# Cross attention: softmax denominators added on GpSimd over key tiles, value bias moved to y

## The diff under test

`sums` for each key tile is gone. GpSimd adds the four key tiles of each head into `acc` (12 additions of 128 x 512 per group, each as soon as its exponential is there), and TensorE multiplies `acc` by the ones once per group, at the place of the last of the four `sums`. Exponentials that reuse a probability tile now also wait for the addition that reads it. The value bias is no longer added by GpSimd to v: VectorE copies the projected values straight into `v`, and the bias is added to y in the two instructions that split y into its high and low parts. To make room for `acc`, the residual is held in a ring of two tiles in place of four, with its loads and stores spread over groups 1 and 2 and its bias additions placed between the additions of probabilities.

```diff
-        res = a.sb("res", [P, TT, DIM])
+        res = a.sb("res", [P, RES_RING, DIM])
+        acc = a.sb("acc", [P, GROUP, SEQ])
...
-                        if g == 2:
-                            if not first:
-                                for t in range(TT):
-                                    store(b - 1, t)
-                            load_res(b)
+                        if g == 1 and not first:
+                            store(b - 1, 0)
+                            load_res(b - 1, 2)
+                            store(b - 1, 1)
+                            load_res(b - 1, 3)
+                        if g == 2:
+                            if not first:
+                                store(b - 1, 2)
+                                store(b - 1, 3)
+                            load_res(b, 0)
+                            load_res(b, 1)
...
+                def add_probs(b, g, kt):
+                    t = GROUPS * b + g
+                    for h in range(GROUP):
+                        n = GROUP * kt + h
+                        pool.wait_ge(s["exp_made"], STEPS * t + n + 1)
+                        if kt == 1:
+                            at_least(pool, s["summed"], t)
+                            first_part = prob[:, h, :]
                         else:
+                            pool.wait_ge(s["added"], ADDS * t + n - 2 * GROUP + 1)
+                            first_part = acc[:, h, :]
+                        pool.tensor_tensor(acc[:, h, :], first_part, prob[:, n % P_RING, :], ALU.add).then_inc(s["added"], 1)
...
                 def batch(b, first, last):
-                    keep_v(b)
-                    if not last:
-                        norm(b + 1)
-                    res_bias(b)
+                    for g in range(GROUPS):
+                        if g == 2 and not first:
+                            res_bias(b - 1, 3)
+                        add_probs(b, g, 1)
+                        if g == 1 and not last:
+                            norm(b + 1)
+                        if g == 3:
+                            res_bias(b, 0)
+                            res_bias(b, 1)
+                        add_probs(b, g, 2)
+                        if g == 1 and not first:
+                            res_bias(b - 1, 2)
+                        add_probs(b, g, 3)
...
-                def sums(b, g, kt):
+                def sums(b, g):
+                    pe.wait_ge(s["added"], ADDS * (t + 1))
+                    at_least(pe, s["y_made"], t)
                     for h in range(GROUP):
-                        mm = pe.matmul(p_sum[h * HEAD:(h + 1) * HEAD, :], ones[:, :], prob[:, (GROUP * kt + h) % P_RING, :],
-                                       start=(kt == 0), stop=(kt == TT - 1))
+                        mm = pe.matmul(p_sum[h * HEAD:(h + 1) * HEAD, :], ones[:, :], acc[:, h, :], start=True, stop=True)
...
-                        k_steps(5)
-                        sums(b, g, 0)
-                        k_steps(6, 7)
+                        k_steps(5, 6, 7)
...
                         k_steps(9)
-                        sums(b, g, 1)
                         q_next(2)
...
                         k_steps(14)
-                        sums(b, g, 2)
                         q_next(7)
...
                         q_next(15)
-                        sums(b, g, 3)
+                        sums(b, g)
...
-                    act.activation(yh[:, g, :], y[:, g % Y_RING, :], ACT.Copy).then_inc(s["yh_made"], 1)
+                    act.activation(yh[:, g, :], y[:, g % Y_RING, :], ACT.Identity, bias=bv_c[:, g:g + 1]).then_inc(s["yh_made"], 1)
...
+                    if n < P_RING:
+                        at_least(act, s["added"], ADDS * (t - 1) + n + GROUP + 1)
+                    elif n < P_RING + GROUP:
+                        act.wait_ge(s["added"], ADDS * t + n - P_RING + 1)
...
-                    dve.tensor_tensor(yl[:, g, :], y[:, g % Y_RING, :], yh[:, g, :].bitcast(F32), ALU.subtract).then_inc(s["yl_made"], 1)
+                    dve.scalar_tensor_tensor(out=yl[:, g, :], in0=y[:, g % Y_RING, :], scalar=bv_c[:, g:g + 1], in1=yh[:, g, :].bitcast(F32),
+                                             op0=ALU.add, op1=ALU.subtract).then_inc(s["yl_made"], 1)
...
-                    dve.tensor_copy(v_next[:, t, :], p_work[:, place[0], :]).then_inc(work_read[place[0]], 1)
+                    dve.tensor_copy(v[:, t, :], p_work[:, place[0], :]).then_inc(work_read[place[0]], 1)
```

More of the change, by code:

```diff
@@ L1070, in cross_attention @@
         Y_RING = 2
+        RES_RING = 2
+        ADDS = (TT - 1) * GROUP
         P_RING = 2 * GROUP
@@ L1091, in cross_attention @@
         m_int = a.sb("m_int", [P, SEQ], I32)
-        m01 = a.sb("m01", [P, SEQ])
         m_any = a.sb("m_any", [P, 1])
@@ L1099, in cross_attention @@
         bk_c = a.sb("bk_c", [P, GROUPS])
-        bv_b = a.sb("bv_b", [P, DIM])
+        bv_c = a.sb("bv_c", [P, GROUPS])
         bo_b = a.sb("bo_b", [P, DIM])
@@ L1113, in cross_attention @@
         p_work = a.ps("p_work", [P, 2, SEQ])
-        names = ("const_made stacks_set w_hi w_lo b_loaded x_loaded c_loaded m_loaded res_loaded res_stored res_ready "
+        names = ("const_made stacks_set w_hi w_lo b_loaded x_loaded c_loaded m_loaded res_ready "
                  "m_flag m_max m_scaled m_made scale_made ln_stats ln_aggr ln_veps ln_rstd ln_done xh_made ch_made "
-                 "q_hi q_lo k_hi v_kept key_scores query_scores exp_made max_made max_turned max_kept "
+                 "q_hi q_lo k_hi added summed key_scores query_scores exp_made max_made max_turned max_kept "
                  "pv_done recip_made y_made yh_made yl_made").split()
@@ L1120, in cross_attention @@
         w_loaded = [a.sem(f"w_loaded{i}") for i in range(4)]
+        res_loaded = [a.sem(f"res_loaded{i}") for i in range(RES_RING)]
+        res_stored = [a.sem(f"res_stored{i}") for i in range(RES_RING)]
         bias_placed = [a.sem(f"bias_placed{i}") for i in range(SLOTS)]
@@ L1129, in cross_attention @@
         ks_raw = ks[:, :, :, :].bitcast(F32)
-        staged = [v[:, :, :], res[:, :, :], prob[:, 0:GROUP, :], prob[:, GROUP:P_RING, :]]
+        m01 = m_int[:, :].bitcast(F32)
+        staged = [v[:, :, :], acc[:, :, :], prob[:, 0:GROUP, :], prob[:, GROUP:P_RING, :]]
         x1_v, ctx_v, x2_v = (t.rearrange("b (t p) d -> b p t d", p=P) for t in (x1, ctx, x2))
@@ L1216, in stack_fills, with res_fills @@
             return 2 * b + c // SLOTS + 1
+        def res_fills(b, t):
+            return TT // RES_RING * b + t // RES_RING
         def before(b, g):
@@ L1276, in place_max, with load_res @@
                         .then_inc(max_placed[slot], DMA)
-                def load_res(b):
-                    at_least(sp, s["res_stored"], DMA * TT * b)
-                    sp.dma_start(res[:, :, :], element(x1_v, b)).then_inc(s["res_loaded"], DMA)
+                def load_res(b, t):
+                    at_least(sp, res_stored[t % RES_RING], DMA * res_fills(b, t))
+                    sp.dma_start(res[:, t % RES_RING, :], token_tile(x1_v, b, t)).then_inc(res_loaded[t % RES_RING], DMA)
                 def store(b, t):
                     taken(sp, use_out(b, t))
-                    sp.dma_start(token_tile(x2_v, b, t), res[:, t, :]).then_inc(s["res_stored"], DMA)
+                    sp.dma_start(token_tile(x2_v, b, t), res[:, t % RES_RING, :]).then_inc(res_stored[t % RES_RING], DMA)
                 load_mask(0)
-                for col, src in ((bq_c, bq), (bk_c, bk)):
+                for col, src in ((bq_c, bq), (bk_c, bk), (bv_c, bv)):
                     with nc.allow_non_contiguous_dma(reason="a bias column"):
                         sp.dma_start(col[:, :], src.rearrange("(g p) -> p g", p=P)).then_inc(s["b_loaded"], DMA)
-                for b_b, src in ((bv_b, bv), (bo_b, bo)):
-                    sp.dma_start(b_b[:, :], src.rearrange("(o d) -> o d", o=1).to_broadcast([P, DIM])).then_inc(s["b_loaded"], DMA)
+                sp.dma_start(bo_b[:, :], bo.rearrange("(o d) -> o d", o=1).to_broadcast([P, DIM])).then_inc(s["b_loaded"], DMA)
                 load_w(2)
@@ L1309, in batch @@
                                 sp.dma_start(rows[:, :, :], element(x1_v, b + 1)).then_inc(s["x_loaded"], DMA)
-                                sp.wait_ge(s["v_kept"], TT * (b + 1))
+                                filled(sp, use_next(b, C_TURNS[-1]))
                                 sp.dma_start(v_next[:, :, :], element(ctx_v, b + 1)).then_inc(s["c_loaded"], DMA)
+                        if g == 1 and not first:
[3 more added lines that the diff above has]
+                            load_res(b - 1, 3)
                         if g == 2:
                             if not first:
-                                for t in range(TT):
-                                    store(b - 1, t)
-                            load_res(b)
+                                store(b - 1, 2)
+                                store(b - 1, 3)
```

(61 more changed lines are left out.)

## The program it belongs to

```python
qh = proj(q, Wq, bq); kh = proj(k, Wk, bk); vh = proj(v, Wv, bv)   # 16 heads of 32
scores = einsum('bhqd,bhkd->bhqk', qh, kh) / sqrt(32)
scores = where(mask == 0, -1e9, scores)
probs = softmax(scores, axis=-1)          # exp(s - max) / sum over keys of exp(s - max)
ctx = einsum('bhqk,bhkd->bhqd', probs, vh)
return merge(ctx) @ Wo + bo               # and the layer adds x
```

## Baseline

| what | value |
|---|---|
| median of 3 runs | 3208.98 us (3208.28 to 3211.84) |
| profiled execution, span | 3220.9 us |
| PE busy | 2698.7 us (84%) |
| DVE busy | 1877.6 us (58%) |
| ACT busy | 1228.9 us (38%) |
| POOL busy | 452.2 us (14%) |
| `values`, L1477: p_out matmuls, x1024 | 147.0 us busy |
| `sums`, L1483: p_sum matmuls, x1024 | 151.8 us busy |

### One profiled run, no edit

How to read it: one execution, slowest core, us unless ns; L and a number is a source line. 1 busy time by engine, 2 the same in 40 slices (tenths; PEclk the granted TensorE clock), 3 DMA queues, 4 the chain that set the end, 5 groups by cost and what they waited for, 6 DMA issues and landing times. The chain is left out here.

```text
span 3220.9 us, 42946 instructions
## 1 busy us (share of the span) xinstructions
PE 2698.7 (84%) x15280; PEld 1720.5 (53%) x15280; DVE 1877.6 (58%) x2685; ACT 1228.9 (38%) x2120; POOL 452.2 (14%) x592
## 2 busy tenths in 40 slices
PE   7785959596886959586899999899998969999999
PEld 5454536363554535354445545455454437888887
DVE  6573636465563737355767777777777734334332
ACT  4342414242342415222455554555555422222221
POOL 1131312122131313131010010100101000000000
PEclk8897979798998979797999999999999969999999
DMA  3110201111111101013111111111111131100000
GB/s 101 34 30 21 57 20 41 40 40 34 39 32 35 40 20 47 20 34 111 45 52 48 47 43 43 61 54 46 43 46 43 40 114 53 43 27 26 26 31 22
DMA packets 62486, 140.93 MB, mean 44 GB/s; under 512 B 9112, under 2 KB 10136, under 8 KB 57240
## 3 DMA queue, kind: packets, MB, share of 16 engines
q1 hardware_dynamic: 62352, 138.97, 14.2%
HBM read 71.05 MB, written 25.17 MB: 30 GB/s over the span
## 5 line engine op out<-in xcount | busy, mean ns | idle before, releaser
L1800 DVE TENSOR_REDUCE xa_negmax<-xa_p_query 128x1 f32<-128x512 f32 x512 | 343.4, 688 | 180.5 <-PE xa_p_query L1460 174.4
L1645 ACT ACTIVATE xa_prob<-xa_p_key,xa_m_scale 128x512 f32<-128x512 f32 x512 | 335.6, 686 | 205.5 <-PE xa_p_key L1446 200.1
L469 PE MATMUL sa_p_key<-sa_qs,sa_ks 97*128 97x256 f32 (+2 forms) x512 | 151.5, 388 | 284.1 <-DMA sa_qs<-sa_negmax_t 274.2
L899 DVE TENSOR_REDUCE sa_negmax<-sa_p_query 128x1 f32<-128x384 f32 (+3 forms) x384 | 227.7, 597 | 198.9 <-PE sa_p_query L488 196.8
L469 PEld LDWEIGHTS sa_p_key<-sa_qs,sa_ks 97*128 97x128 f32 x512 | 84.0, 194 | 372.8 <-issue 276.4
L1446 PE MATMUL xa_p_key<-xa_qs,xa_ks 98*128 98x512 f32 x512 | 214.8, 451 | 48.0 <-ACT xa_prob L1645 45.4
L1460 PE MATMUL xa_p_query<-xa_ks,xa_qs 97*128 97x512 f32 x512 | 228.6, 451 | 31.3 <-DVE xa_negmax L1800 27.8
L871 DVE TENSOR_TENSOR sa_ks<-sa_ka,sa_ks 32x512 fp32r<-32x512 f32 x128 | 90.5, 707 | 267.1 <-ACT sa_ks L726 265.1
L755 ACT ACTIVATE sa_prob_even<-sa_p_key 128x512 f32<-128x512 f32 x192 | 103.1, 589 | 330.3 <-PE sa_p_key L469 330.3
L487 PE MATMUL sa_p_query<-sa_ks,sa_qs 96*128 96x256 f32 (+2 forms) x512 | 216.8, 455 | 6.8 <-issue 3.1
L1460 PEld LDWEIGHTS xa_p_query<-xa_ks,xa_qs 97*128 97x128 f32 x512 | 97.4, 191 | 191.9 <-DVE xa_negmax L1800 146.1
(11 more groups left out here) (227 smaller groups left out, 5957.5 us busy)
## 6 DMA issues: line engine op xcount, KB each, us to landing
sa_rows<-in_x SPq DMA_DIRECT2D x8, 1024.0 KB, 6.4
sa_qs<-sa_qs SPq DMA_DIRECT2D x32, 256.0 KB, 3.0
sa_ks<-sa_ks SPq DMA_DIRECT2D x32, 256.0 KB, 2.9
sa_res<-in_x SPq DMA_DIRECT2D x8, 1024.0 KB, 5.4
x<-sa_res SPq DMA_DIRECT2D x32, 256.0 KB, 3.3
xa_rows<-x SPq DMA_DIRECT2D x8, 1024.0 KB, 5.6
xa_v_next<-in_ctx SPq DMA_DIRECT2D x8, 1024.0 KB, 5.3
xa_qs<-xa_qs SPq DMA_DIRECT2D x32, 256.0 KB, 2.9
```

What stands on the lines that cost most here:

```text
L469: mm = pe.matmul(p_key[:, n % 2, i * WIDE:i * WIDE + SEQ - start], ks[0:ROWS, slot, h, kt * P:(kt + 1) * P], qs[0:ROWS, slot, h, start:SEQ ...
L899: dve.tensor_reduce(dst, src, AX_X, ALU.max, negate=True).then_inc(s["max_made"], 1)
L1645: act.activation(prob[:, n % P_RING, :], p_key[:, n % 2, :], ACT.Exp, scale=m_scale[:, 0:1]).then_inc(s["exp_made"], 1)
L1800: dve.tensor_reduce(negmax[:, h, qt:qt + 1], p_query[:, n % 2, :], AX_X, ALU.max, negate=True)\
```

## Expected

No engine is full in the cross attention; TensorE's fixed order sets the pace. 70 - 21 - 8 = 41 us gave about 3168 us, stated as 3165 since group 1's wait may partly hide; range 3122 to 3203 us.

## Timing with the edit

Run time went up by 1.0%.

The changed kernel took 3247.03 us (3237.97 to 3256.15, 4 runs) against 3210.41 us: 1.0102 times the kernel before, 95% interval 1.0071 to 1.0133. It is 37 us slower, and the time lies above the forecast range.

A forecast was written before the change was run, and what follows sets the result against it.

The forecast's parts named there:

- The removed sums free TensorE, and VectorE picks up the time: Cross attention: three of four sum blocks gone per group; VectorE's idle behind them returns 0.96, 0.85 and 0.4 us, 70 us in all.
- GpSimd's additions fit in time, except in group 1: Twelve additions take 16.7 us, just done for the last sums; in group 1 TensorE waits some 3 us, 21 us in all.
- Additions slow the low part of y: VectorE's low part of y slows next to GpSimd, counted at 0.25 us per group, 8 us in all.
- The strongest way to the slower side: GpSimd additions stretch to 1.7 us beside VectorE, end 2.5 us after sums are due; about 3235 us; slower overall given 0.09.

## Review

### Why the prediction was wrong

It forecast 3165 us, 44 us faster, and the kernel became 37 us slower. The main cause: while GpSimd adds probability tiles, two kinds of VectorE instruction that work from SBUF to SBUF are held up, the low part of y and the row normalisation of the layer norm, and both stand in VectorE's order ahead of row maxima for which TensorE waits. With the additions left out the kernel took 3157.1 us, with them 3247.0 us: they cost 90 us. Letting GpSimd wait for the low part of y, with all its work kept, took back 50 us of these (3196.9 us). And with all four sums put back on TensorE, so that TensorE never waited for GpSimd's result, the additions still cost 66 us (3269.8 against 3203.4 us).

- **The removed sums free TensorE, and VectorE picks up the time (said: 2.2 us per group, 70 us).** The mechanism was right, the size too large. With four sums and no additions the kernel took 3203.4 us, with one sum and no additions 3157.1: 46 us. In the traces of these two, groups 0, 1 and 3 gained 1.9, 2.1 and 2.4 us, near the 2.2 forecast, but group 2 gained 0.7 us. That group also transposes x and the context between its steps, and it was not looked at apart.
- **GpSimd's additions fit in time, except in group 1, at 21 us.** They took 1.28 to 1.34 us each on average, where 1.39 was forecast. In the changed kernel's trace TensorE's weight load in front of the sums waited 12.4 us for them over the whole execution: 4.4 us in six of the groups 1, and 8.0 us in the very last group, which has no later work to cover the wait. ScalarE waited 0.3 us. The term was oversized, in the kernel's favour, and these waits are too small to make up the 90 us.
- **Additions slow the low part of y by 0.25 us per group, 8 us in all.** This is the step that failed. The row before, a mean of 1.02 us beside 0.69 for its like, was read as an instruction made slower by a fixed amount. In truth the mean mixed two cases: the median was 0.69 us, and only the 14 of 32 that met a residual addition on GpSimd took longer, 0.84 to 1.78 us, as they waited for the running addition to end and were let in there, though others followed it. The change put a running addition beside 31 of the 32, and let four of them wait out a whole gapless run of additions. The instruction took 2.62 us on average and 10.07 us at worst, and TensorE stood still behind it. With GpSimd made to wait for it, 50 us came back, against the 8 us forecast. The normalisation, with 0.54 us each before, was not on the list at all; it went to 1.26 us.
- **The strongest way to the slower side was said to be additions that stretch to 1.7 us.** That would have been a loss by late sums. It did not come: the additions averaged 1.34 us at most, and VectorE's instructions were held. That the time of 3247 us lies near the 3235 us given for that case is chance.

The Trainium skill, "SBUF — State Buffer", section "Who interferes with whom", states that VectorE and GpSimd share a pair of SBUF ports under an exclusive lock, that a VectorE instruction with two SBUF inputs contends with a GpSimd instruction that reads SBUF, and that `tensor_scalar` can contend when it runs in a two-port mode. The traces agree on who is held: the low part of y (two SBUF inputs) and the normalisation (a `tensor_scalar`) are slowed, and the reductions from PSUM stay at 686 ns. Which mode the normalisation ran in no trace shows. The Trainium skill, same page, section "Summary: rules for kernel authors", says that "the second one to issue **fully blocks** until the first finishes". In 26 of 32 cases the trace of the changed kernel agrees, with the low part of y done 0.55 us after the running GpSimd instruction. In four the measurement goes further: one VectorE instruction of 10.00 us stayed held across seven more GpSimd instructions.

The clock took part as a follower. After the hold of 10.00 us, in which TensorE stood for 8.5 us, its matmuls took 0.63 us in place of 0.40. The granted clock was 1.00 (2.4 GHz) in the stretch in which TensorE stopped, 0.50 (1.2 GHz) while it stood and when it began again, and 1.00 again from 2088 us on:

```profile
2072.00:2076.00 4.00, 2.87 (x15) 1.08 (x14) 4.00 (x3) 2.64 (x5) 4.00 (x4) 1.00 0.00 0
...
2079.00:2083.00 4.00, 0.00 (x0) 0.00 (x0) 4.00 (x2) 0.00 (x0) 3.46 (x3) 0.50 0.00 0
2083.00:2085.00 2.00, 1.33 (x3) 1.14 (x4) 1.71 (x4) 0.07 (x1) 0.00 (x0) 0.50 0.00 0
...
2088.00:2091.00 3.00, 3.00 (x14) 2.44 (x13) 2.08 (x3) 0.76 (x2) 0.00 (x0) 1.00 0.00 0
```

Over the hold and the 13 us behind it that comes to 0.71 and 0.89:

```profile
2072.00:2085.00 13.00, 4.20 (x18) 2.22 (x18) 12.71 (x6) 2.72 (x6) 10.46 (x9) 0.71 0.00 0
2085.00:2098.00 13.00, 13.00 (x57) 8.72 (x57) 6.32 (x10) 3.82 (x6) 1.28 (x1) 0.89 0.09 20
```

Over 1600 to 2500 us it was 0.91 in the changed kernel, 0.97 before, 0.97 again with the three sums gone and the additions left out, and 0.95 with all the additions and GpSimd waiting for the low part of y. So the lower clock comes with the holds and adds to their price, and not from the removed matmuls. How much of the 90 us it makes up was not measured apart. An estimate from the profiled executions: the same 14512 matmuls were busy for 2639.0 us in the changed kernel and 2602.7 us with the additions left out, 36 us more.

The four long holds account for 35 us of the loss by the lengths of their groups. The short ones, where the low part of y waits for one running addition, cost as well: group 2, which had no long hold, took 37.6 us on average in the changed kernel and 35.0 with GpSimd waiting for the low part of y, 21 us over its eight turns. The kernel with four sums and additions had no long hold at all in its profiled execution and still lost 66 us.

The 40 us between the kernel whose GpSimd waits for the low part of y (3196.9 us) and the one without additions (3157.1 us) lie by the traces almost wholly in group 1, where the normalisation is. No run covered the normalisation alone, but the last element of each trace speaks for it: it has the additions in its group 1 and nothing to normalise, and there the group took 28.5 us in both kernels, where in the other seven elements it took 34.1 against 29.5 us. With four sums per group, with and without additions, it was 30.9 us in both. In those groups the additions also do not come late behind the variances, but where nothing on TensorE waited for them the loss in the other groups 1 was there all the same.

One thing stays open: what decides whether the low part of y gets its turn between two additions (1.09 us in one group 3) or only when GpSimd runs dry (10.00 us in another with the same instructions). The two starts lie 0.54 and 0.91 us ahead of the end of the residual addition, but a low part of y that started 0.93 us ahead of the end of an addition was let in at that end, so the distance alone does not decide.

### What to carry to other kernels

Work moved to an idle GpSimd is not free when it streams SBUF tiles: list VectorE's instructions in the same stretch that read two SBUF tiles, or work on one tile from SBUF to SBUF as the normalisation does, and ask which of them TensorE waits behind. Price each at the rest of a running GpSimd instruction (here 1.05 to 1.78 us in place of 0.74), and the worst case at GpSimd's longest gapless run, not at a share of one instruction. If the work stays on GpSimd, break its run with a wait on that VectorE result: here 79 us of waiting on GpSimd saved 50 us of the kernel.

### What the runs showed of the hardware that was not expected

A VectorE instruction of 0.74 us took 10.00 us beside GpSimd additions that follow each other without a gap, and was done 0.55 us after GpSimd paused; so were the other three of 10.07, 9.99 and 7.48 us. GpSimd does not yield between instructions each time. In the same place of another element it was let in at the end of the residual addition that was running, and was done after 1.09 us:

```profile
1935.00 2.51 POOL L1372 TENSOR_TENSOR xa_res<-xa_res,xa_bo_b 128x512 f32<-128x512 f32 x2
...
1936.97 1.09 DVE L1850 SCALAR_TENSOR_TENSOR xa_yl<-xa_y,xa_bv_c,xa_yh 128x512 fp32r<-128x512 f32 x1
1937.47 2.99 POOL L1368 TENSOR_TENSOR xa_acc<-xa_acc,xa_prob 128x512 f32<-128x512 f32 x2
```

Not every VectorE instruction with two SBUF inputs suffered much: the low parts of the queries (32 x 512) took 704 ns on average in the changed kernel over 1600 to 2600 us, against 743 ns before and 681 ns without additions.

The changed kernel's times lie between 3238 and 3256 us, those of the kernel whose GpSimd waits for the low part of y between 3191 and 3199. A count of long holds that differs between executions could do that, but it is not shown: only one execution of each was profiled, and the kernel before, with no long hold in its profiled execution, spread over 3203 to 3220 us in 15 runs.
